# Gate matmuls split 18 and 18, a reordered fourth evaluation, and the last attention in two groups of four batches

## What was changed

GRU_CUT falls from 4 to 3, so that 18 gate matmuls stand behind the fourth evaluation and 18 behind the first. In the fourth evaluation VectorE computes the linear part ahead of the third split of tanh, and the base ahead of the third split of the hidden state. ScalarE loads its table ahead of the gate projections. The last attention handles four batches at once: batch g of a group has its eight dimensions on the partitions from 32g, with constants prepared on VectorE ahead of the recurrence (masks, a folded output matrix). Keys and values come from one product; the row maximum is added in PSUM behind a repeated query product; mask, reciprocal and weighting are done once for four batches. Copies of the old attention's weights and its memsets on GpSimd are gone, and two batches go out in one store. Of the last attention's TensorE functions the diff shows the new text; the old one stands above.

```diff
-GRU_CUT = 4
+GRU_CUT = 3
...
+            act.preload_act_table_set("sigmoid_and_others")
             act.wait_ge(prep_ready, 1)
...
-            act.preload_act_table_set("sigmoid_and_others")
             nc.scalar.copy(gh_ps[:, 4:6, PARTS, :], bhn[:]).then_inc(gi_slot_ready, 1)
...
+            def act_x3(c):
+                act.wait_ge(x3_tr, c + 1)
+                nc.scalar.copy(x1[:, 2 * c:2 * c + 2, :], t3_bank[c].rearrange("p (b n) -> p b n", b=2)).then_inc(x3n_act, 1)
+
+            def act_kv3(q):
+                act.wait_ge(kv3_mm, q + 1)
+                nc.scalar.copy(kv3[:, q, :], kv3_bank[q][:, 0:D]).then_inc(kv3_ready, 1)
+
+            def act_q3(q):
+                act.wait_ge(q3_mm, q + 1)
+                nc.scalar.activation(q3[:, q, :], q3_bank[q][:, 0:D], ACT.Identity, bias=row_of[:, DH:DH + 1]).then_inc(q3_ready, 1)
+
+            def act_v3(q):
+                act.wait_ge(v3_tr, q + 1)
+                v_ps = v3_bank[q][:, 0:D].rearrange("p (t g j) -> p t g j", t=2, g=4)
+                nc.scalar.copy(vt3[:, q, :, :, 0:DH], v_ps[:, :, :, 2 * DH:3 * DH]).then_inc(vt3_ready, 1)
+
+            def act_q3m(q):
+                act.wait_ge(max3_mm, q + 1)
+                nc.scalar.activation(q3m[:, q, :], q3_bank[q][:, 0:D], ACT.Identity, bias=row_of[:, DH:DH + 1]).then_inc(q3m_ready, 1)
+
+            def act_pt3(b):
+                act.wait_ge(st3_ready, b + 1)
+                nc.scalar.activation(pt3[:, b, :], st3_bank[b % 4], ACT.Exp).then_inc(pt3_ready, 1)
+
+            act.wait_ge(consts3_ready, 1)
+            act_x3(0)
+            act_x3(2)
+            for q in range(2):
+                act_kv3(q)
+                act_q3(q)
+                act_v3(q)
+            act_q3m(0)
+            for g in range(4):
+                act_pt3(g)
+            act_q3m(1)
+            for g in range(4):
+                act_pt3(4 + g)
...
-            nc.vector.scalar_tensor_tensor(lin_q4[:], qe[3][:], 1.0 / 3.0, q_mix[:], ALU.mult, ALU.add)
+            nc.vector.scalar_tensor_tensor(lin_q4[:], qe[3][:], 1.0 / 3.0, q_mix[:], ALU.mult, ALU.add).then_inc(lin_q4_ready, 1)
             if more2:
                 dve_h_rest(dve, i + 2)
             dve_t_rest(dve, n)
             dve_cub(dve, n, qe[3])
+            dve.wait_ge(lin_q4_ready, i + 1)
+            dve_lin(dve, STEP[3], pv[3], lin_q4).then_inc(lin_ready, 1)
             dve_t_part3(dve, n)
-            dve_lin(dve, STEP[3], pv[3], lin_q4).then_inc(lin_ready, 1)
+            dve.wait_ge(lin_ready, i + 1)
+            dve_base(dve, STEP[3])
             dve.wait_ge(p_third_ready, i + 1)
             if more2:
                 dve_h_part3(dve)
-            dve.wait_ge(lin_ready, i + 1)
-            dve_base(dve, STEP[3])
             dve.wait_ge(base_ready, n)
...
+            const(nc.vector.tensor_copy(fold[:, :, 0:DH], dim_of[:].unsqueeze(1).to_broadcast([P, 4, DH])))
+            const(nc.vector.tensor_copy(w3q[:, 0:DH], w3[:, 0, :]))
+            const(nc.vector.tensor_copy(w3kv[:, 0:DH], w3[:, 1, :]))
+            const(nc.vector.tensor_copy(w3kv[:, 2 * DH:3 * DH], w3[:, 2, :]))
+            dve.wait_ge(l3_step, consts[0])
+            dve.wait_ge(addrow_ready, 1)
+            for g in range(4):
+                at = slice(32 * g, 32 * g + 32)
+                const(nc.vector.tensor_scalar(mask3[at], mask[at, g:B:4, :], dim_row[at, 0:1], None, ALU.mult))
+                const(nc.vector.tensor_scalar(add3[at], addrow[at, g:B:4, :], row_of[at, DH:DH + 1], row_of[at, DH + 1:DH + 2], ALU.mult, ALU.add))
+            dve.wait_ge(wo4_mm, 1)
+            nc.vector.tensor_copy(wo4[:], bank[3][:, 0:P]).then_inc(consts3_ready, 1)
...
+            def dve_x3(c):
+                dve.wait_ge(x3_tr, c + 1)
+                nc.vector.tensor_copy(x1[:, 2 * c:2 * c + 2, :], t3_bank[c].rearrange("p (b n) -> p b n", b=2)).then_inc(x3n_dve, 1)
+
+            def dve_k3(q):
+                dve.wait_ge(kv3_ready, q + 1)
+                nc.vector.scalar_tensor_tensor(k3[:, q, :], kv3[:, q, :], 1.0 / math.sqrt(DH), mask3[:, q, :], ALU.mult, ALU.mult).then_inc(k3_step, 1)
+                dve.wait_ge(k3_step, q + 1)
+                nc.vector.tensor_tensor(k3[:, q, :], k3[:, q, :], add3[:, q, :], ALU.add).then_inc(k3_ready, 1)
+
+            def dve_max3(b):
+                dve.wait_ge(s3_ready, b + 1)
+                nc.vector.tensor_reduce(mx3[:, b // 4, 2 * (b % 4):2 * (b % 4) + 2], s3_bank[b].rearrange("p (t k) -> p t k", t=2),
+                                        AX.X, ALU.max).then_inc(mx3_ready, 1)
+
+            def dve_nm3(q):
+                dve.wait_ge(mx3_ready, 4 * q + 4)
+                nc.vector.tensor_scalar(nm3[:, q, :, :, DH + 1], mx3[:, q, :].rearrange("p (g t) -> p g t", t=2), -1.0, None, ALU.mult).then_inc(nm3_ready, 1)
+
+            def dve_rec3(q):
+                dve.wait_ge(den3_mm, q + 1)
+                nc.vector.reciprocal(rec3[:, q, :], den3_bank[q][:, 0:D]).then_inc(rec3_step, 1)
+                dve.wait_ge(rec3_step, 2 * q + 1)
+                nc.vector.tensor_tensor(rec3[:, q, :], rec3[:, q, :], mask3[:, q, :], ALU.mult).then_inc(rec3_step, 1)
+
+            def dve_heads3(q):
+                dve.wait_ge(rec3_step, 2 * q + 2)
+                dve.wait_ge(y3_mm, q + 1)
+                nc.vector.tensor_tensor(heads3[:, q, :], y3_bank[q][:, 0:D], rec3[:, q, :], ALU.mult).then_inc(heads3_ready, 1)
+
+            def dve_out3(c):
+                dve.wait_ge(out3_mm, c + 1)
+                nc.vector.tensor_tensor(out3[:, 2 * c:2 * c + 2, :], o3_bank[c].rearrange("p (b n) -> p b n", b=2), x1[:, 2 * c:2 * c + 2, :], ALU.add).then_inc(out3_ready, 1)
+
+            dve_x3(1)
+            dve_x3(3)
+            dve_k3(0)
+            for g in range(4):
+                dve_max3(g)
+            dve_nm3(0)
+            dve_k3(1)
+            for g in range(4):
+                dve_max3(4 + g)
+            dve_nm3(1)
+            dve_rec3(0)
+            dve_heads3(0)
+            dve_out3(0)
+            dve_out3(1)
+            dve_rec3(1)
+            dve_heads3(1)
+            dve_out3(2)
+            dve_out3(3)
...
+            pe.wait_ge(l3_step, 12)
+            nc.tensor.matmul(bank[3][:, 0:P], fold[:].rearrange("p g j -> p (g j)"), wo[:], start=True, stop=True).then_inc(wo4_mm, 1)
...
+            def rows_of(g):
+                return slice(32 * g, 32 * g + 32)
+            def x3_natural(c):
+                for m in range(4):
+                    mm = nc.tensor.transpose(t3_bank[c][:, P * m:P * m + P], xs[:, :, m % 2, 2 * c + m // 2], ident[:])
                 mm.then_inc(x3_tr, 1)
+            def keys3(q):
+                pe.wait_ge(x3n_act, q + 1)
+                pe.wait_ge(x3n_dve, q + 1)
+                for g in range(4):
+                    mm = nc.tensor.matmul(kv3_bank[q][rows_of(g), 0:D], w3kv[:], x1[:, 4 * q + g, :], start=True, stop=True)
+                mm.then_inc(kv3_mm, 1)
+            def queries3(q):
+                for g in range(4):
+                    mm = nc.tensor.matmul(q3_bank[q][rows_of(g), 0:D], w3q[:], x1[:, 4 * q + g, :], start=True, stop=True)
+                mm.then_inc(q3_mm, 1)
+            def values3(q):
+                pe.wait_ge(kv3_ready, q + 1)
+                for t in range(2):
+                    mm = nc.tensor.transpose(v3_bank[q][:, P * t:P * t + P], kv3[:, q, P * t:P * t + P], ident[:])
+                mm.then_inc(v3_tr, 1)
             def scores3(b):
+                q, first = b // 4, b % 4
+                if first == 0:
+                    pe.wait_ge(q3_ready, q + 1)
+                    pe.wait_ge(k3_ready, q + 1)
+                    if q:
+                        pe.wait_ge(vt3_ready, q + 1)
+                if q and first == 2:
                     pe.wait_ge(mx3_ready, b)
                 for t in range(2):
+                    for g in (first, first + 1):
+                        mm = nc.tensor.matmul(s3_bank[4 * q + g][:, D * t:D * t + D], q3[rows_of(g), q, P * t:P * t + P],
+                                              k3[rows_of(g), q, :], start=True, stop=True)
+                        if t:
+                            mm.then_inc(s3_ready, 1)
+            def queries3_again(q):
+                pe.wait_ge(q3_ready, q + 1)
+                for g in range(4):
+                    nc.tensor.matmul(q3_bank[q][rows_of(g), 0:D], w3q[:], x1[:, 4 * q + g, :], start=True, stop=False)
+            def max_rows3(q):
+                pe.wait_ge(nm3_ready, q + 1)
                 for t in range(2):
+                    for g in range(4):
+                        mm = nc.tensor.matmul(q3_bank[q][rows_of(g), P * t:P * t + P], nm3[:, q, g, t, :], ident[:], start=False, stop=(t == 1))
+                mm.then_inc(max3_mm, 1)
             def scores3_t(b):
+                q, first = b // 4, b % 4
+                if first == 0:
+                    pe.wait_ge(q3m_ready, q + 1)
+                if q:
+                    pe.wait_ge(pt3_ready, b - 2)
```

(110 more changed lines are left out.)

93 lines of the change are left out of this document (14 added, 79 removed).

## What the kernel has to compute

```python
def _L0_cond_ref(x, mask, Wq, Wk, Wv, b):        # 16 heads of 8
    Q, K, V = (proj(Wq), proj(Wk), proj(Wv))
    att = jnp.einsum('bhqd,bhkd->bhqk', Q, K) * (1.0 / math.sqrt(Dh))
    ...
    return y.transpose(0, 2, 1)

def _L1_cond_ref(initial_state, inputs, W_ih, W_hh, b_ih, b_hh):
    def cell(h, x):
        gi = x @ W_ih + b_ih
        gh = h @ W_hh + b_hh
        ...
        r = jax.nn.sigmoid(i_r + h_r)
        z = jax.nn.sigmoid(i_z + h_z)
        n = jnp.tanh(i_n + r * h_n)
        h_new = (1.0 - z) * n + z * h
        return (h_new, h_new)
    ...

def _L2_cond_ref(q0, p0, input_drive_seq, coupling, bias):
    def _derivative(q, p, drive, coupling, bias):
        i_couple = jnp.tanh(q) @ coupling.T
        dq = q - q ** 3 / 3.0 - p + drive + i_couple + bias
        dp = EPSILON * (q + ALPHA - BETA * p)
        return (dq, dp)

    def _rk4_step(q, p, drive, coupling, bias):
        dq1, dp1 = _derivative(q, p, drive, coupling, bias)
        dq2, dp2 = _derivative(q + 0.5 * DT * dq1, p + 0.5 * DT * dp1, drive, coupling, bias)
        dq3, dp3 = _derivative(q + 0.5 * DT * dq2, p + 0.5 * DT * dp2, drive, coupling, bias)
        dq4, dp4 = _derivative(q + DT * dq3, p + DT * dp3, drive, coupling, bias)
        q_next = q + DT / 6.0 * (dq1 + 2 * dq2 + 2 * dq3 + dq4)
        ...

def _L3_cond_ref(x, mask, Wq, Wk, Wv, Wo):
    xt = jnp.transpose(x, (0, 2, 1))
    q = xt @ Wq[1]                                # one head of 8
    k = xt @ Wk[1]
    v = xt @ Wv[1]
    scores = jnp.einsum('bqd,bkd->bqk', q, k) * sqrt_dk_inv
    scores = scores * hmask + (1.0 - hmask) * -1e+30
    attn = jax.nn.softmax(scores, axis=2) * vmask
    head = attn @ v
    heads = jnp.tile(head, (1, 1, num_header))
    out = heads @ Wo
    return jnp.transpose(out, (0, 2, 1))
x = x + _L0_cond_ref(x, cond_2048, ...)
x = x + _L1_cond_ref(cond_2048, x, ...)           # x: 8 x 128 x 256 float32
x = x + _L2_cond_ref(cond_2048, cond_2048, x, ...)
x = x + _L3_cond_ref(x, cond_2048, ...)
```

## Where the time went without the edit

| | |
|---|---|
| time, median of 3 runs | 980.11 us (971.41 to 983.1) |
| profiled execution: time, span | 976.91 us, 975.0 us |
| busy: TensorE, VectorE, ScalarE, GpSimd | 741.2, 799.9, 427.7, 466.4 us |
| mean granted TensorE clock | 0.613 of full speed; 0.50 from 250 to 900 us, 1.00 from 930 to 960 us |
| chain that ended last, by engine | VectorE 63%, TensorE 14%, ScalarE 13% |
| recurrence | from 213.1 to 910.0 us |
| one step, fourth coupling to fourth coupling | 600.10 to 605.50 us |
| table load of ScalarE ahead of the recurrence | 211.45 us, 1.28 us long |
| last attention | from 910.06 us to the end of the span |

### Profiler output for the unedited kernel

One profiled execution on the slowest core, in us unless ns is written; L12 is line 12 of the kernel. 1 busy time (PEld: TensorE's weight loads), 2 busy tenths in 40 slices (PEclk: granted clock), 3 DMA queues, 4 the chain that ended last, 5 costly groups with the idle time before them and its releaser, 6 DMA issues.

```text
span 975.0 us, 48752 instructions
## 1 busy us (share of the span) xinstructions
PE 741.2 (76%) x18376; PEld 597.1 (61%) x18376; DVE 799.9 (82%) x5679; ACT 427.7 (44%) x2049; POOL 466.4 (48%) x2213
## 2 busy tenths in 40 slices
PE   4577777877777777777777777777777777777797
PEld 1322323346767677767677777777777777777574
DVE  5667766019999999999999999999999999999466
ACT  2346666344444444444444444444444444444321
POOL 6422222026565656565656565655565656565100
PEclk9779999585555555555555555555555555555799
DMA  8233100000000000000000000000000000000000
GB/s 227 81 100 96 46 4 5 1 1 3 5 4 5 4 4 4 4 4 4 3 5 4 4 4 4 4 5 3 5 4 4 4 4 4 5 4 4 1 17 28
DMA packets 9955, 17.59 MB, mean 18 GB/s; under 512 B 3450, under 2 KB 6328, under 8 KB 9592
## 3 DMA queue, kind: packets, MB, share of 16 engines
q1 hardware_dynamic: 8456, 13.03, 4.8%
q10 hardware_dynamic: 1264, 1.44, 0.4%
HBM read 4.62 MB, written 1.26 MB: 6 GB/s over the span
## 4 chain that ended last, share of the span: by engine, by line
DVE 63%; PE 14%; ACT 13%; issue 6%; SPq 2%; DMA 2%; ACTq 1%; POOL 0%; POOLq 0%; DVEq 0%
DVE tst L666 8%; DVE tst L670 7%; DVE cub L675 6%; DVE base L683 5%; ACT tst L500 5%; DVE u L661 4%; DVE p L686 4%; PE psum L1068 4%; DVE gsum L655 4%; ACT rz L482 3%; PE psum L1131 2%; DVE q L689 2%; DVE p_raw L686 2%; DVE lin_dp L696 2%; ACT pt L571 2%
## 5 line engine op out<-in xcount | busy, mean ns | idle before, releaser
L958 PE MATMUL psum<-tst,cpl_parts 128*128 128x8 bf16 x12288 | 412.6, 169 | 155.7 <-ACT tst L500 155.4
L958 PEld LDWEIGHTS psum<-tst,cpl_parts 128*128 128x128 bf16 x12288 | 371.3, 105 | 188.9 <-ACT tst L500 188.0
L942 PE MATMUL psum<-hst,whh_parts 128*128 128x24 bf16 (+2 forms) x4608 | 159.1, 174 | 7.1 <-DVE hst L651 2.7
L942 PEld LDWEIGHTS psum<-hst,whh_parts 128*128 128x128 bf16 x4608 | 143.6, 104 | 15.2 <-issue 6.0
L500 ACT ACTIVATE tst<-q 128x16 f32<-128x16 f32 x256 | 55.5, 217 | 176.4 <-DVE q L689 176.4
L666 DVE TENSOR_TENSOR tst<-tst 128x16 f32<-128x16 f32 x512 | 94.1, 184 | 29.2 <-ACT tst L500 19.7
L859 DVE TENSOR_REDUCE mx<-psum 128x2 f32<-128x512 f32 x128 | 85.4, 687 | 32.5 <-PE psum L1035 31.2
L670 DVE TENSOR_TENSOR tst<-tst 128x16 f32<-128x16 f32 x512 | 100.2, 196 | 0.0
L683 DVE SCALAR_TENSOR_TENSOR base<-cub,lin 128x16 f32<-128x16 f32 x512 | 86.1, 168 | 0.2
L503 ACT ACTIVATE sq<-q 128x16 f32<-128x16 f32 x384 | 78.6, 205 | 0.0
L360 POOL TENSOR_TENSOR lin_qd<-drive_half,q 128x16 f32<-128x16 f32 x128 | 28.5, 223 | 98.9 <-DVE q L773 98.5
(11 more groups left out here) (175 smaller groups left out, 1531.5 us busy)
## 6 DMA issues: line engine op xcount, KB each, us to landing
qs<-q_parts SPq DMA_DIRECT2D x48, 64.0 KB, 2.0
ks<-k_parts SPq DMA_DIRECT2D x48, 64.0 KB, 2.0
mask<-in_cond ACTq DMA_DIRECT2D x1, 1024.0 KB, 5.3
xn<-in_x SPq DMA_DIRECT2D x1, 1024.0 KB, 7.7
qs<-fill SPq DMA_DIRECT2D x2, 512.0 KB, 8.5
ks<-fill SPq DMA_DIRECT2D x2, 512.0 KB, 11.3
result<-qs SPq DMA_DIRECT2D x8, 128.0 KB, 1.7
whh<-in_L_cond_W_hh SPq DMA_DIRECT2D x1, 768.0 KB
```

Of the source, the lines that this page charges most:

```text
L942: mm = nc.tensor.matmul(gh_ps[:, j, 0:g, :], whh_parts[:, w, k, P * j:P * j + P], h_up[:, 0:g, k, :], start=(w == 0 and k == 0), stop=(w = ...
L958: mm = nc.tensor.matmul(couple_ps[:, o, :], cpl_parts[:, w, k, P * o:P * o + P], t_up[:, g, k, :], start=(g == 0 and w == 0 and k == 0), s ...
```

## A guess before measuring

Bounds: the recurrence's chain of coupling matmuls, VectorE update and tanh; in the tail, TensorE and a per-batch chain with a 1.76 us reciprocal. 980 - 14 - 28 - 1 = 937 us, 8 times in 10 between 924 and 953.

## Measured

Run time went down by 4.2%.

The kernel after took 935.88 us (median of 4 runs, 930.13 to 941.79) against 978.31 us (971.41 to 983.1, 4 runs): ratio 0.9575, 95% interval 0.9522 to 0.9627, faster by some 42 us. The profiled execution took 930.13 us with a span of 928.3 us, 46.7 us under the 975.0 us of before. It was the fastest of the four. The two traces split that span difference as follows (recurrence: from the first tanh to the first transpose of the last attention).

The account below looks back on a forecast made before the run.

Parts of the forecast that it names:

- main term: Last attention: four batches on separate overlapping TensorE tiles, two reciprocals instead of eight; about 37 us left, gain 28 us.
- recurrence term of 14 us: Recurrence: gate split and reordered fourth evaluation together save 0.10 to 0.15 us a step, 13 to 19 us, taken as 14.
- one part: Gate matmuls behind the fourth evaluation: 18 instead of 24 let the next coupling start 0.10 us earlier.
- the other: Fourth evaluation: base moved ahead of the hidden-state remainder on VectorE frees about 0.05 us before the new state.
- the transposes at 5.5 us: Last attention: its transposes were claimed to take 5.5 us at the low clock.
- The other pieces: Last attention: projections and copies 4 us, two rounds of scores, maxima, exponentials about 6.5 each, sums through store 14 together.
- The gate matmuls split 18 and 18: Recurrence: gates gone some 0.2 us earlier, next coupling starts 0.10 us sooner; six moved matmuls fill a gap.
- The reordered fourth evaluation: Fourth evaluation: new state waits on VectorE's own queue after the coupling; moving base forward frees about 0.05 us a step.
- The table load moved ahead: Ahead of the gate projections: moving the table load there returns about 1 us.

## Afterwards

### Why the prediction was right, and where a step of it failed

The forecast was 937 us; 935.88 us were measured. Its main term was right for its reason. Of its recurrence term of 14 us, 8 us came: one part was put too high and the other came to nothing. A difference of 7.8 us that the change didn't make stands in the profiled pair. That the sum came so near is in part luck.

**The main cause is the last attention: 64.94 us before, 35.29 us after, 29.65 us of gain (forecast 28).** The forecast held that four batches on separate tiles of 32 rows or columns overlap on TensorE. With every product put on the whole array, all else kept, the last attention took 58.83 us: eight float32 products of 256 columns then took 3.62 us and not 1.07, and eight score products with 32 contraction rows 3.72 us and not 1.16, all at the full clock. So 23.5 us of the gain are the overlap. The other 6 us are the merged passes and whatever else is new, with two reciprocals of 1.76 us where there were eight. The packed attention took 35.29 to 39.31 us in the four kernels that have it, so in its slowest execution the overlap is worth 19.5 us and the whole gain is 25.6 us; the kernel on the whole array was traced once. The Trainium skill, TensorEngine Tiling (Array Packing), Theoretical Speedup, puts the gain of tiles of 32 at up to four times; the trace agrees with 3.4 times for these sums at the full clock. In the section PSUM Bottleneck of the same page the Trainium skill warns that copying out of PSUM may then become the bottleneck; the trace agrees, as the chain of waits after shows for other passes that read PSUM (start, us, what):

```profile
898.91 1.15 PE psum L1249 x16
900.06 2.47 DVE qs L950 x4
...
912.52 1.04 PE psum L1286 x16
...
913.58 1.77 DVE qs L959
```

VectorE's four maxima take twice as long as the score products of all four batches, and one reciprocal longer than the eight products of the sums. The forecast had the transposes at 5.5 us at half clock, eight times the 0.69 us that two take by themselves. They did run at half clock (0.50), but in a row one starts every 0.213 us, and all sixteen took 3.68 us. The other pieces came to 31.6 us where the forecast's add up to 31.5.

**The gate matmuls split 18 and 18: the wait was right, its worth too high.** The first coupling of each step stood behind 24 gate matmuls and started 0.149 us behind its tanh; with 18 it starts 0.056 us behind it, 0.093 us sooner, where 0.10 was forecast. But it ends only 0.067 us sooner, as the coupling itself grew from 0.787 to 0.813 us: its end now stands 0.33 us behind the third split of its tanh, as in the fourth evaluation, where before the distance was 0.39 us. From one tanh to the next the first evaluation fell from 1.397 to 1.331 us, which is 8.4 us over 127 steps. The six matmuls that moved behind the first coupling cost the second nothing: its wait stays at 0.055 us. The split alone shortened the recurrence by 12.4 us, from 692.79 to 680.43: there the fourth evaluation was shorter too, 1.367 us against 1.397. That second part isn't explained, and other executions with the same recurrence have less of it: 1.381 us with the new split, 1.388 with the old one.

**The reordered fourth evaluation: this step failed.** It was forecast to free about 0.05 us a step, some 6 us of which the 14 that were taken hold little, since the new state came that much behind the coupling it reads. The wait did fall, from 0.091 to 0.037 us, but the coupling became longer by as much, 0.883 us against 0.833, and the fourth evaluation took 1.399 us where it took 1.397. The forecast read the slack at the end of VectorE's queue and overlooked what the moved operations delayed. Two results of that queue are awaited elsewhere. The coupling ends 0.33 us behind the third split of tanh, which the linear part now precedes. The gate matmuls start 0.146 us behind the third split of the hidden state, which base now precedes, and hold the next coupling if they end late. With the split of tanh alone put back ahead of the linear part, the coupling fell to 0.827 us, but base then had to wait for the linear part just ahead of it, the split of the hidden state ended 0.107 us later, and the recurrence took 694.55 us. Made alone, with 24 gate matmuls behind the fourth evaluation, the reorder lengthened the recurrence by 10 us, to 702.74; the 18 of the new split just fit. Its cost beside the split is known only roughly: two kernels with the new split and the reorder have a recurrence of 684.64 and 683.14 us, two with the new split and the old order 680.43 and 682.91 us. So the recurrence gained 8.15 us between the profiles, where 14 was forecast: the first evaluation's 8.4 us, and nothing from the fourth.

**The table load moved ahead:** 1.14 us shorter from the end of the gate projections to the first tanh, 1 forecast; in all eight traces this stretch is 6.50 to 6.56 us with the load there and 5.42 to 5.44 us without. Memsets on GpSimd went there too, and the two weren't separated.

**What the sum didn't hold.** These terms give 38.9 us between the two profiles, and the spans differ by 46.7. The rest lies ahead of the recurrence, where the execution before had half the clock from about 169 to 191 us and the one after all of it. The change took copies off GpSimd in that part, so it had to be asked whether they cost the time. They ran from 44.6 to 48.5 us in the trace before, and at the 57th of the first attention's 64 exponentials the two traces still stand 0.12 us apart (164.76 and 164.88). The difference arises behind it. From that exponential to the end of the gate projections it is 38.1 us in all six traces that kept the full clock there, two of kernels with the copies and four without, and 45.9 and 46.3 us in the two whose clock was halved for over 20 us, the kernel before and the one with the new split and the old order. So these 7.8 us go with the granted clock of an execution, and not with the change. Without them the profiled pair would differ by 38.9 us, where the forecast had 43; that the medians differ by 42.4 can't be credited to the forecast's terms alone, and how the clock stood here in the executions without a profile isn't known. What makes the clock fall in one execution and not in another stays open.

### What to carry to other kernels

Small products of several batches can gain much when each has its own tile of the array: here, with the passes already merged, that was worth 19.5 to 23.5 us, and all else that is new in the last attention 6 us. Where an operation waits for two things, taking one wait away gives back only the distance to the other: the first coupling stopped waiting for the gate matmuls and was then held by the split of its tanh. Before an operation is moved forward in a full queue, look for who waits for the results that it pushes back; a wait that disappears at the end may reappear inside the operation that feeds it. And where executions differ by as much as a term of the sum, compare stretches of the trace that start at the same instruction, not the whole times.

### What the runs showed of the hardware that was not expected

Within the packed last attention TensorE loses the full clock (2.4 GHz) again that it had been granted a few us after the start. The windows of the last attention after (columns as above, granted clock behind POOL):

```profile
897.00:907.00 10.00, 7.08 (x100) 3.90 (x92) 5.62 (x12) 4.39 (x11) 0.00 (x0) 1.00 0.01 2
907.00:917.00 10.00, 6.06 (x84) 3.21 (x84) 4.41 (x7) 2.80 (x6) 0.00 (x0) 1.00 0.00 0
917.00:924.00 7.00, 5.40 (x46) 2.29 (x44) 3.89 (x5) 0.00 (x0) 0.00 (x0) 0.76 0.22 77
...
917.00:921.00 4.00, 3.91 (x38) 1.69 (x36) 2.30 (x3) 0.00 (x0) 0.00 (x0) 0.57 0.21 69
```

of the kernel after with the old order of the fourth evaluation, whose last attention is the same:

```profile
907.00:917.00 10.00, 8.18 (x100) 4.24 (x100) 5.32 (x11) 3.82 (x10) 0.00 (x0) 0.89 0.01 2
917.00:927.00 10.00, 7.57 (x80) 3.92 (x80) 2.97 (x6) 3.38 (x7) 0.00 (x0) 0.66 0.00 0
```

and of the kernel with every product on the whole array:

```profile
910.00:920.00 10.00, 9.44 (x53) 8.34 (x52) 0.46 (x2) 3.22 (x7) 0.00 (x0) 1.00 0.01 2
920.00:930.00 10.00, 8.48 (x46) 7.19 (x46) 2.75 (x5) 1.22 (x3) 0.00 (x0) 1.00 0.00 0
930.00:940.00 10.00, 9.41 (x43) 7.63 (x41) 2.60 (x3) 1.43 (x3) 0.00 (x0) 1.00 0.00 0
```

In the packed attention TensorE had sat waiting for maxima, exponentials and reciprocals before the clock fell to 1.2 GHz. It fell 24 us after the attention's start in the trace after, and 15 to 16 us after it in the three other kernels that have the packed attention. On the whole array TensorE went from product to product and the clock stayed full until its last products. The same packed attention took 35.29 us in the first of these four traces and 37.82, 39.26 and 39.31 us in the others. A packed group itself shows what the clock costs: the sums of four batches took 1.07 us at the full clock and 1.94 us in the stretch at 0.57.
